# A graph-network kernel without its setup program, and with layer-1 groups weighed in their own round

### What is the reference?

```python
h = relu(layernorm(x))
# layer 0: GIN
messages = h[src] + relu(edge_attr @ We + be)
agg = segment_sum(messages, dst, N)
h = (1 + epsilon) * h + agg
h = relu(batchnorm(h @ W1 + b1, g1, beta1))   # mean and variance over all nodes
h = relu(batchnorm(h @ W2 + b2, g2, beta2))
x = x + h
# layer 1: GCN
h = relu(layernorm(x))
deg = segment_sum(1, src, N); dis = where(deg > 0, rsqrt(deg), 0)
msgs = (dis[src] * dis[dst])[:, None] * h[dst]
x = x + segment_sum(msgs, src, N) @ Wl.T + bl
```

### What was edited?

The setup program is gone. Its steps stand at the head of each engine's main program, split in two: what the first block needs, and what can come later. Source indices have a semaphore of their own, and GpSimd's gathers wait for these, not for the whole setup. The first block of x is loaded behind the source indices, the second behind the first edge features, then come the zero stores, then the third block. The weights and the columns (`weights`) are waited for in the second round, as `params` is now only the edge weights and epsilon. Ramps and key padding (`gpsimd_ramps`) run on GpSimd between the second and the third group of gathers; constants of one and zero are set by VectorE. The temporary tiles of the setup lie in two blocks of the ring of x, whose first loads wait until these are used. ScalarE takes the second root after it has applied the first block.

In layer 1 `weigh(k)` runs in round k, ahead of `compare(k + 1)`, where before it ran in round k + 1, ahead of `stats(k + 3)`. ScalarE evicts payload 0 in round 1 ahead of `relu(2)`. The landing of the last four stores of the third pass is told to GpSimd by TensorE, not by SyncE.

```diff
-            EARLY_BIG = 2
+            EARLY_BIG = 3
...
-                with nc.Block() as block:
-                    @block.sync
...
+            def sync_setup(sp):
+                sp.dma_start(flat(src_i), src_tiles[:, :]).then_inc(indices, 16)
+                for h in range(2):
+                    load_big(sp, 0, 0, h)
+                sp.dma_start(flat(dst_i), dst_tiles[:, :]).then_inc(dst_indices, 16)
+                sp.wait_ge(cleared, 1)
+                for j in range(J):
+                    sp.dma_start(WeB[DE * j:DE * (j + 1), D * j:D * (j + 1)], We[:, :]).then_inc(params, 16)
+                    sp.dma_start(beB[0:1, D * j:D * (j + 1)], be.rearrange("(a d) -> a d", a=1)).then_inc(params, 16)
+
+            def sync_empty(sp):
+                sp.wait_ge(zeroed, 1)
+                sp.dma_start(table[N:ROWS, :].rearrange("(p r) d -> p (r d)", p=P), zeros).then_inc(emptied, 16)
+                for lo in range(0, beyond.shape[1], zeros.shape[1]):
+                    n = min(zeros.shape[1], beyond.shape[1] - lo)
+                    sp.dma_start(beyond[:, lo:lo + n], zeros[:, 0:n]).then_inc(emptied, 16)
+
+            def scalar_setup(act):
+                act.dma_start(epst, epsilon.rearrange("(a d) -> a d", a=1).broadcast_to((P, 1))).then_inc(params, 16)
+                for w, t in ((W1, w1[:, :]), (W2, w2[:, :]), (Wl, wl)):
+                    act.dma_start(t, w[:, :]).then_inc(weights, 16)
...
+            def gpsimd_setup(pool):
+                pool.memset(WeB[:, :], 0.0).then_inc(cleared, 1)
+                pool.memset(lneps[:, :], EPS).then_inc(const, 1)
+                pool.memset(ones[:, :], 1.0).then_inc(const, 1)
+                pool.memset(ident[:, :], 0.0).then_inc(const, 1)
+                pool.wait_ge(const, 3)
+                pool.affine_select(out=ident[:, :], in_=ident[:, :], compare_op=ALU.not_equal, fill=1.0,
+                                   base=0, pattern=[[-1, P]], channel_multiplier=1).then_inc(const, 1)
+                pool.wait_ge(indices, 16)
+
+            def gpsimd_ramps(pool):
+                pool.wait_ge(zeroed, 2)
...
+                pool.wait_ge(turned, 2)
...
+            def vector_setup(dve):
+                dve.memset(zeros, 0.0).then_inc(zeroed, 1)
+                dve.memset(order[:, :], 1.0).then_inc(zeroed, 1)
...
+                dve.wait_ge(params, 16 * N_PARAMS)
...
+                dve.wait_ge(indices, 16)
+                dve.wait_ge(dst_indices, 16)
+                for k, i in ((src_k, src_i), (dst_k, dst_i)):
+                    dve.tensor_copy(flat(k), flat(i)).then_inc(turned, 1)
+
+            def vector_weights(dve):
+                dve.wait_ge(weights, 16 * N_WEIGHTS)
+                dve.tensor_scalar(w1[:, :], w1[:, :], sign[:, 0:1], None, ALU.mult).then_inc(placed, 1)
+                dve.wait_ge(wl_turned, 1)
+                dve.tensor_copy(wlT[:, :], psum[2][:, 0:D]).then_inc(placed, 1)
...
+                        if k == SETUP:
+                            sp.wait_ge(marks, MARKS)
+                            sp.wait_ge(placed, 2)
+                            sp.wait_ge(sized, 6)
+                        if k == XR - 1:
+                            sp.wait_ge(emptied, 16 * N_EMPTIED)
...
-                    for k in range(NL):
+                    sync_setup(sp)
+                    load(0)
+                    for h in range(2):
+                        load_big(sp, 0, 1, h)
+                    sync_empty(sp)
+                    sp.wait_ge(g_xs[0], 16 * J)
+                    for h in range(2):
+                        load_big(sp, 0, 2, h)
+                    for k in range(1, NL):
                         load(k)
...
+                    gpsimd_setup(pool)
                     for g in range(NL):
+                        if g == 2:
+                            gpsimd_ramps(pool)
...
+                    vector_setup(dve)
                     stats(0)
                     chains(0, None)
                     chains(None, 0)
                     stats(1)
                     chains(1, None)
-                    start_places(dve)
                     for k in range(NL):
+                        if k == 1:
+                            vector_weights(dve)
+                            dve.wait_ge(marks, MARKS)
+                            start_places(dve)
...
+                    scalar_setup(act)
                     root(0)
-                    root(1)
                     features(0)
                     for k in range(NL):
                         if has_block(k):
                             apply(k)
+                        if k == 0:
+                            root(1)
...
                 keys(0)
                 keys(1)
-                for k in range(seen_landed, NB):
-                    landed(k)
...
                     if k + 1 < NL:
                         invert(k + 1)
-                    if k:
-                        weigh(k - 1)
                     if k + 2 < NL:
                         stats(k + 2)
-                    if k == 1:
-                        compare(1)
-                    if k and k + 1 < NL:
+                    weigh(k)
+                    if k + 1 < NL:
                         compare(k + 1)
-                weigh(NL - 1)
...
                     if k >= 2:
                         keep(2 * k - 3)
+                    if k == 1:
+                        keep(0)
                     if k + 1 < NL:
                         relu(k + 1)
                     if k + 2 < NL:
                         root(k + 2)
-                    if k:
+                    if k > 1:
                         keep(2 * k - 2)
...
                 steps(pe, NB, B, step, 2)
+                pe.wait_ge(p3_landed, TOLD)
+                for k in range(TOLD, NB):
+                    pe.wait_ge(p3_out[k % B], 16 * (k // B + 1))
+                    pe.sem_inc(p3_landed, 1)
```

More of the change, by code:

```diff
@@ L311, in load_big @@
                 sp.dma_start(xb[u].rearrange("p c d -> p (c d)")[:, part], big_rows(x, XR * i + u)[:, part]).then_inc(n_xin[h][u], 16)
[L314 to L326, removed]
-                with nc.Block() as block:
-                    @block.sync
[L330 to L404, removed]
-                        dve.wait_ge(sized, 5)
-                        dve.tensor_scalar(sign[:, 0:1], eps1[:, 1:2], -2.0, 1.0, ALU.mult, ALU.add).then_inc(sized, 1)
-                        dve.wait_ge(sized, 6)
-                        dve.tensor_scalar(gain[:, 0:CN], unit[:, :], eps1[:, 0:1], sign[:, 0:1], ALU.mult, ALU.mult).then_inc(sized, 1)
-                        dve.tensor_scalar(w1[:, :], w1_raw[:, :], sign[:, 0:1], None, ALU.mult).then_inc(sized, 1)
-                        dve.wait_ge(wl_turned, 1)
-                        dve.tensor_copy(wlT[:, :], psum[2][:, 0:D]).then_inc(placed, 1)
-                    @block.tensor
[L414 to L417, removed]
@@ new lines, in preln_gin_then_gcn @@
+            params = sem("params"); weights = sem("weights"); indices = sem("indices"); dst_indices = sem("dst_indices")
+            cleared = sem("cleared"); const = sem("const"); zeroed = sem("zeroed"); marks = sem("marks")
+            turned = sem("turned"); placed = sem("placed"); sized = sem("sized"); emptied = sem("emptied"); wl_turned = sem("wl_turned")
+            MARKS = 2 + 2 + 5
+            N_PARAMS = 2 * J + 1
+            N_WEIGHTS = 3 + 1 + 7
+            SETUP = XR - 2
+            assert SETUP in LAST and XR - 1 in LAST
@@ new lines, in preln_gin_then_gcn, with setup_only @@
+            zeros = aside[LAST.index(XR - 1)][:, 0:(ROWS - N) // P * D]
+            N_EMPTIED = 1 + -(-beyond.shape[1] // zeros.shape[1])
+            used_aside = [0]
+            def setup_only(n, dt=f32):
+                lo = used_aside[0]
+                used_aside[0] = lo + n
+                assert used_aside[0] <= wide
+                t = aside[LAST.index(SETUP)][:, lo:lo + n]
+                return t if dt == f32 else t.bitcast(dt)
+            wl, epst, eps1 = setup_only(D), setup_only(1), setup_only(2)
@@ new lines, in preln_gin_then_gcn @@
+            trash_i, iota_i, number_i = setup_only(SPARE_ROWS, i32), setup_only(QW, i32), setup_only(1, i32)
+            ends_i, held_i = setup_only(NB, i32), setup_only(NS, i32)[0:1, :]
+            def sync_setup(sp):
[7 more added lines that the diff above has]
+                    sp.dma_start(beB[0:1, D * j:D * (j + 1)], be.rearrange("(a d) -> a d", a=1)).then_inc(params, 16)
@@ new lines, in sync_empty @@
+            def sync_empty(sp):
[8 more added lines that the diff above has]
+                    act.dma_start(t, w[:, :]).then_inc(weights, 16)
+                act.dma_start(blB[:, :], bl.rearrange("(a d) -> a d", a=1).broadcast_to((P, D))).then_inc(weights, 16)
+                for n, v in enumerate((b1, g1, beta1, b2, g2, beta2, bl)):
+                    act.dma_start(cols[:, n:n + 1], v.rearrange("(p a) -> p a", a=1)).then_inc(weights, 16)
```

(70 more changed lines are left out.)

### Where does the old version spend its time?

One profiled execution on the slowest core, in us unless ns is written; L12 is line 12 of the kernel. 1 busy time (PEld: TensorE's weight loads), 2 busy tenths in 40 slices (PEclk: granted clock), 3 DMA queues, 4 the chain that ended last, 5 costly groups with the idle time before them and its releaser, 6 DMA issues.

```text
span 1815.6 us, 25715 instructions
## 1 busy us (share of the span) xinstructions
PE 1348.4 (74%) x6474; PEld 845.5 (47%) x6474; DVE 1290.5 (71%) x4725; ACT 1165.4 (64%) x2008; POOL 1213.9 (67%) x1005
## 2 busy tenths in 40 slices
PE   2745565649999999997999988777777676767760
PEld 0123333326678555554444444344334566666660
DVE  5999999977676645454777755454545999999960
ACT  3999999998964767775777666555555344444430
POOL 6666666656888887677675005657673588888887
PEclk9986666659999999999999999999999799999995
DMA  6999999974557999987866499999999466556553
GB/s 217 366 353 344 340 345 338 310 217 72 71 93 190 348 347 350 325 317 284 238 208 202 154 409 403 396 407 404 404 404 383 128 89 93 93 91 94 88 68 33
DMA packets 198072, 454.49 MB, mean 250 GB/s; under 512 B 45040, under 2 KB 96896, under 8 KB 191700
## 3 DMA queue, kind: packets, MB, share of 16 engines
q1 hardware_dynamic: 120670, 399.87, 60.3%
q0 software_dynamic: 75264, 52.35, 19.9%
q10 hardware_dynamic: 2016, 0.92, 0.2%
HBM read 285.58 MB, written 167.44 MB: 250 GB/s over the span
## 4 chain that ended last, share of the span: by engine, by line
DMA 24%; DVE 17%; PE 15%; POOL 9%; issue 6%; ACT 3%; SPq 1%; POOLq 0%; ACTq 0%; DVEq 0%
DMA work<-y_feature_major 10%; PE psum L1138 9%; DMA out_dram<-big 6%; POOL out_dram L206 6%; DMA rows<-out_dram 4%; DMA out_dram<-big,places 3%; PE psum L1028 2%; DVE work L1358 2%; DVE m_st L1311 2%; POOL out_dram L1277 2%; DVE rows L1358 2%; DVE work L1307 2%; DVE work L1345 2%; DVE rows L1345 2%; PE psum L985 2%
## 5 line engine op out<-in xcount | busy, mean ns | idle before, releaser
L206 POOL DMA_INDIRECT out_dram<-big,places x196 | 317.9, 1622 | 111.7 <-issue 81.0
L1265 POOL DMA_INDIRECT big<-out_dram,dst_i x196 | 200.3, 1022 | 240.0 <-issue 210.1
L1277 POOL DMA_INDIRECT out_dram<-big,places x196 | 311.6, 1590 | 72.4 <-issue 51.3
L1454 PE MATMUL psum<-work,w 128*128 128x512 f32 x392 | 200.8, 637 | 90.3 <-ACT work L1398 90.1
L507 POOL DMA_INDIRECT big<-in_x_dram,src_i x196 | 192.4, 982 | 99.2 <-issue 65.0
L732 POOL DMA_INDIRECT norm<-inv_sqrt_degree,src_i x196 | 185.1, 945 | 70.9 <-issue 64.8
L1286 DVE TENSOR_SCALAR work<-work,cols 128x1024 f32<-128x1024 f32 x98 | 74.7, 762 | 183.7 <-ACT work L1406 183.6
L1028 PE MATMUL psum<-work,w 128*128 128x512 f32 x392 | 184.4, 593 | 0.2 <-ACT work L1079 0.2
L1398 ACT ACTIVATE work<-work,bn_t,bn_s 128x1024 f32<-128x1024 f32 x66 | 81.8, 1240 | 152.5 <-DMA work<-y_feature_major 149.4
L1138 PE MATMUL psum<-work,w 128*128 128x512 f32 x392 | 170.7, 598 | 8.2 <-ACT work L1128 8.2
L620 ACT ACTIVATE big<-big,n_nm,n_rs 128x128 f32<-128x128 f32 x400 | 156.3, 484 | 0.0
(11 more groups left out here) (194 smaller groups left out, 3100.7 us busy)
## 6 DMA issues: line engine op xcount, KB each, us to landing
work<-y_feature_major SPq DMA_DIRECT2D x132, 512.0 KB, 6.6
rows<-out_dram SPq DMA_DIRECT2D x98, 512.0 KB, 6.2
rows<-in_x_dram SPq DMA_DIRECT2D x98, 512.0 KB, 12.0
out_dram<-big SPq DMA_DIRECT2D x73, 528.0 KB, 14.1
y_feature_major<-work SPq DMA_DIRECT2D x66, 512.0 KB, 5.2
big<-in_x_dram SPq DMA_DIRECT2D x50, 512.0 KB, 7.6
n_x<-in_x_dram SPq DMA_DIRECT2D x48, 512.0 KB, 7.7
out_dram<-big SPq DMA_DIRECT2D x24, 1024.0 KB, 5.8
```

Source lines behind the costliest of these rows:

```text
L206: pool.indirect_dma_start(out=table[:, :], out_offset=bass.IndirectOffsetOnAxis(ap=dest[:, t:t + 1], axis=0), in_=flat(msgs)[:, t * D:(t + ...
L1265: pool.indirect_dma_start(out=edge_rows[:, g * J + j, :], out_offset=None, in_=out[:, :], in_offset=bass.IndirectOffsetOnAxis(ap=dst_i[:, ...
L1277: pool.indirect_dma_start(out=out[:, :], out_offset=bass.IndirectOffsetOnAxis(ap=dest[:, n:n + 1], axis=0), in_=edge_rows[:, n, :], in_off ...
L1454: m = nc.tensor.matmul(psum[u % 2][:, h * BANK:(h + 1) * BANK], w2[:, :], feats[u % 2][:, h * BANK:(h + 1) * BANK], start=True, stop=True)
```

### How fast was the old version?

| | before |
|---|---|
| median of three runs | 1816.06 us |
| profiled execution | 1817.33 us |
| its span | 1815.6 us |
| PE busy | 1348.4 us (74%) |
| DVE (VectorE) busy | 1290.5 us (71%) |
| ACT (ScalarE) busy | 1165.4 us (64%) |
| POOL (GpSimd) busy | 1213.9 us (67%) |
| DMA | 454.49 MB, mean 250 GB/s |
| L206, scatters of layer 0 on POOL, x196 | 317.9 us busy, 111.7 idle before |
| L1277, scatters of layer 1 on POOL, x196 | 311.6 us busy, 72.4 idle before |

### Did it help?

New time over old: 0.9957, so close to no change.

The changed kernel takes 1808.79 us (median of six runs, 1806.22 to 1810.19) against 1816.03 us for the kernel before (six runs, 1814.75 to 1817.5): a ratio of 0.9957, 95% interval 0.9944 to 0.997. On another chip, further down, the same kernel came to 0.9929 (0.9912 to 0.9946) of the kernel before. The profiled execution took 1806.73 us, with a span of 1805.0 us, one of the faster of the six.

A forecast was written before the change was run, and what follows sets the result against it. The prediction took the start to be bound by waiting behind the setup program: 1816.1 - 10 (earlier layer-norm stage) - 0.5 (layer 1) = 1805.6 us; it predicted 1805.5 us, 8 times in 10 within 1802 to 1811.

The forecast's parts named there:

- The gathers and the start of the stage: Kernel start: gathers can move by 11.5 us, so the third block's statistics and the layer-norm stage start about 10 us earlier.
- the zero stores would share the queues with the loads: Kernel start: a reservation against the 11.5 us gather move, that moved zero stores share queues with loads; no separate size.
- A shift of the stage's start should reach the end whole: Layer-norm stage to kernel end: later chain lengths stay unchanged, so the stage's roughly 10 us lead carries through whole.
- Layer 1, 0.5 us: Layer 1, GpSimd's scatters: only the idle 3.67 us before one scatter depends on when the next group is weighed; 0.5 us counted.
- The way to a slower kernel: Layer 1: VectorE waits for TensorE's product, passing GpSimd's scatters by 0.4 us; 49 rounds cost 20 us; slower chance 0.04.

### Why was the prediction right, and which of its steps was off?

**Main cause.** The kernel became faster because its layer-norm stage runs about 10 us earlier, and that by letting the first gathers (the indirect loads of source rows) go as soon as the source indices have landed. With only the gathers held back until the weights had landed, and with them what waits for them (the load of the third block, the ramps), the kernel took 1.0000 times the time of the kernel before (0.9991 to 1.0009). With the setup part of the change alone, layer 1 as before, it took 0.9942 (0.9928 to 0.9956), with the layer-1 part alone 0.9997 (0.9987 to 1.0006). The prediction, 1805.5 us with a range of 1802 to 1811, named this cause; 1808.79 was measured.

**The gathers and the start of the stage: right.** The prediction took from the trace that the gathers could move by 11.5 us and the third block's statistics by about 10. The first gather moved from 15.63 to 4.67 us, by 11.0, and the third block's statistics from 33.51 to 23.79, by 9.7. Only 2.8 us of this come with the first block's own statistics (14.94 to 12.10). The greater part are two waits: before, VectorE waited 3.77 and 3.56 us for the first two groups of gathered rows, afterwards for neither. The kernel before:

```profile
14.71 1.28 ACT L614 ACT_TABLE_LOAD   x1 [14.71 <-PEq L328]
...
22.16 0.87 DVE L527 BATCH_NORM_STATS2 n_st<-big 128x6 f32<-128x128 f32 x4 [3.77 <-DMA big<-in_x_dram,src_i]
...
24.20 0.28 DVE L539 RECIPROCAL n_iv<-n_sd 128x20 f32<-128x20 f32 x1 [0.38 <-ACT n_sd L614]
...
31.57 0.88 DVE L527 BATCH_NORM_STATS2 n_st<-big 128x6 f32<-128x128 f32 x4 [3.56 <-DMA big<-in_x_dram,src_i]
```

**The order of the small transfers: not in the prediction, and a condition of the gain.** The prediction feared that the zero stores would share the queues with the loads. Where they stand behind two blocks of x, VectorE waits in its first rounds 7.22 us for the biases of the edge weights and 0.55 for gathered rows, and for no other load; whether the zero stores lengthen these two was not isolated. Put ahead of the first block, with the gathers still early at 4.62 us, they held up the issue of the loads of x and of the biases behind them: VectorE waited 16.13 us for the biases, and the kernel took 0.9984 of the time before (0.9975 to 0.9994), against 0.9942. So early gathers are needed and are not enough: with the gathered rows late the whole gain was gone, with the biases late more than half of it.

**"A shift of the stage's start should reach the end whole": right in the main, with 1 to 2 us lost on the way in most traces.** VectorE's pace in the layer-norm stage held: from the third block's statistics to the last block's took 347.4 us before, 347.1 after. In the trace of the changed kernel the lead of 9.7 us was 10.0 at the stage's end, 8.7 at the first pass's last product and 10.6 at the last scatter, so it reached the end whole. In three further traces with the new setup, taken on other chips than that of the kernel before, it was 10.8 to 11.7 us at the stage's end and 6.6 to 8.0 at the last scatter. The first pass, from its first load to its last product, took 283.3 to 285.4 us in these four traces and 282.2 to 283.7 in four traces without the full lead (the kernel before, the layer-1 part alone, the zero stores first, the gathers held); TensorE waited there 12.4 to 15.1 us for loads of the table against 11.2 to 13.3. So 1 to 2 us are probably given back in that pass, in three traces of four; why these loads are waited for longer is open. Behind it the traces differ without order: the kernel with the gathers held, which has no lead, lost another 2.2 us there.

These 1 to 2 us do not explain why the medians show 7.2 us where 10.5 was predicted. The profiled executions of the two kernels lie 10.6 us apart (1817.33 and 1806.73), and six runs of the changed kernel spread over 4 us; in a second comparison, on another chip, the setup part alone gained 10.4 us (1818.17 to 1807.79), in a third the whole change 11.7 (1820.94 to 1809.23). The predicted 10.5 lies between these, and how near a single comparison comes to it is in part luck.

**Layer 1, 0.5 us: right, and small.** The prediction said that the first payload's copy waited for TensorE and not for its place in ScalarE's order. With the copy moved ahead of the third normalisation ScalarE stood idle 3.43 us before it, and with the layer-1 part alone the first scatter stood at 1430.62 us, 1430.45 before. A wait of 3.67 us on GpSimd became two of 1.19; in another trace of the same kernel it became one of 2.19. From first to last scatter layer 1 took 375.39 to 377.59 us in five traces with this part and 377.95 to 378.50 in three without it, 1.3 us between the means, which the times cannot tell from nothing: on one chip the whole change and its setup part took 0.9929 (0.9912 to 0.9946) and 0.9938 (0.9919 to 0.9956).

**The way to a slower kernel did not occur.** The prediction priced it at 0.4 us in each of 49 rounds, if VectorE had to wait for TensorE's product. In all of layer 1 VectorE waited for such a product once, 0.7 us, and GpSimd's idle time ahead of the scatters was 70.2 us, 72.4 before.

**A small loss that nobody asked for.** Before, ScalarE's table load (of the line that takes the square root) ran at 14.71 us, right behind the end of the setup program, while the engine had nothing to do. In the change it stands behind the wait for the first variance, at 16.90, and VectorE waits 1.72 us for the first root where it waited 0.38. The Trainium skill, in "ScalarE: Activation LUTs", section "What ACT_TABLE_LOAD costs", gives about 1283 ns for the load and about 1380 ns for a drain, at each switch to another set of functions. The trace agrees with the first, 1.28 us, and shows no second at this first load: the root begins at 18.19, 1.29 us after the load began.

### What carries over to other kernels?

A setup program that every engine must finish is worth taking apart when a slow chain starts behind it: list what the first round's last input waits for (here a gather that needs one index list), and give that a semaphore of its own. Then order the small transfers of the first round ahead of the large ones that nobody waits for yet, since a lead won on one input is lost on the next late one. And read a lead at every stage's border, in more than one trace and beside traces of kernels without it: here differences of 1 to 3 us between stages came up in kernels with the same start too, and the gain itself was 7.2 us in one comparison and 11.7 in another.

### What was not expected of the hardware?

What stood behind the zero stores in SyncE's queue was late already at its issue: two loads of x took 2.56 us to issue behind them, 0.90 without them ahead, and the last bias was issued at 13.92 us instead of 5.53. The place of the table load was the other surprise: 1.28 us that had run in idle time now begin only when the wait for the first variance has ended (16.90 us), and 1.3 us more of VectorE's waiting follow. What moved the load behind that wait was not tested.
